# Attention and expert tower on one core: residual with tokens on partitions, routing per chunk, results scattered by token

**Profiler page.** How to read it: one execution, slowest core, us unless ns; L and a number is a source line. 1 busy time by engine, 2 the same in 40 slices (tenths; PEclk the granted TensorE clock), 3 DMA queues, 4 the chain that set the end, 5 groups by cost and what they waited for, 6 DMA issues and landing times. The chain is left out here.

```text
span 1799.5 us, 27070 instructions
## 1 busy us (share of the span) xinstructions
PE 1639.7 (91%) x8252; PEld 876.0 (49%) x8253; DVE 991.2 (55%) x2386; ACT 813.6 (45%) x1684; POOL 248.5 (14%) x417
## 2 busy tenths in 40 slices
PE   6997879999789993749999999999979999999999
PEld 3685646555378882413333333333444444444443
DVE  7544476625234443558888888887234444344443
ACT  4433333334245551314676677667513333333333
POOL 0000000000670515701421211111100000000000
PEclk9999999999989996858999999999969999999999
DMA  6000000032132321220210011000231122112300
GB/s 222 1 1 1 7 1 1 1 115 108 44 98 58 93 70 49 77 67 28 80 48 17 28 37 37 24 15 2 95 71 26 53 53 53 26 28 53 53 1 12
DMA packets 68219, 83.29 MB, mean 46 GB/s; under 512 B 9337, under 2 KB 52990, under 8 KB 66950
## 3 DMA queue, kind: packets, MB, share of 16 engines
q1 hardware_dynamic: 61478, 71.17, 13.8%
q0 software_dynamic: 4096, 8.40, 1.6%
q10 hardware_dynamic: 2536, 2.36, 0.4%
HBM read 58.50 MB, written 23.20 MB: 45 GB/s over the span
## 5 line engine op out<-in xcount | busy, mean ns | idle before, releaser
L1131 DVE TENSOR_TENSOR arena_b<-arena_b,arena_a 128x512 f32<-128x512 f32 x256 | 177.1, 693 | 274.5 <-ACT arena_b L1312 264.1
L1025 DVE TENSOR_REDUCE arena_b<-low 128x1 f32<-128x512 f32 x384 | 252.3, 686 | 55.9 <-PE low L1673 50.8
L1673 PE MATMUL low<-arena_a 96*128 96x512 bf16 (+3 forms) x640 | 227.8, 365 | 41.6 <-DMA arena_a<-qk_parts 29.2
L1286 ACT ACTIVATE arena_c<-high 128x512 f32<-128x512 f32 (+3 forms) x426 | 217.2, 540 | 96.2 <-PE high L1694 94.5
L1312 ACT ACTIVATE arena_b<-low,arena_b 128x512 f32<-128x512 f32 x192 | 131.7, 687 | 213.2 <-PE low L1774 213.2
L1774 PE MATMUL low<-xnT,arena_a 128*128 128x512 f32 x384 | 197.0, 596 | 0.8 <-DVE arena_c L1113 0.8
L1673 PEld LDWEIGHTS low<-arena_a 96*128 96x128 bf16 x640 | 64.6, 102 | 234.8 <-DVE arena_b L1025 108.5
L1706 PE MATMUL high<-arena_c,arena_b 128*32 128x512 f32 (+3 forms) x1280 | 156.1, 543 | 0.0
L1694 PE MATMUL high<-arena_a 99*128 99x512 bf16 (+3 forms) x426 | 149.6, 357 | 1.9 <-ACT arena_c L1286 1.8
L1286 ACT ACTIVATE arena_c<-low 128x512 f32<-128x512 f32 (+1 forms) x214 | 115.7, 541 | 60.6 <-PE low L1694 60.0
L1245 ACT ACTIVATE arena_b<-low,arena_b 128x128 f32<-128x128 f32 x320 | 91.2, 368 | 111.9 <-PE low L1608 111.9
(11 more groups left out here) (296 smaller groups left out, 2338.6 us busy)
## 6 DMA issues: line engine op xcount, KB each, us to landing
arena_a<-leaf_rows SPq DMA_DIRECT2D x8, 2048.0 KB, 14.5
arena_a<-in_w SPq DMA_DIRECT2D x4, 2048.0 KB, 19.1
arena_a<-qk_parts SPq DMA_DIRECT2D x28, 192.0 KB
xbuf<-arena_b SPq DMA_DIRECT2D x2, 2560.0 KB, 21.6
arena_b<-xbuf SPq DMA_DIRECT2D x80, 64.0 KB, 1.8
ybuf<-arena_b SPq DMA_DIRECT2D x80, 64.0 KB, 1.5
arena_a<-in_f SPq DMA_DIRECT2D x2, 2048.0 KB, 10.1
arena_a<-qk_parts SPq DMA_DIRECT2D x28, 128.0 KB
```

Source lines behind the costliest of these rows:

```text
L1025: nc.vector.tensor_reduce(got, bank[r % SB][:, 0:w], X, ALU.max).then_inc(bank_read, 1)
L1131: nc.vector.tensor_tensor(h, h, pbc[:, c % 2, k // KF, :], ALU.mult).then_inc(weighed, 1)
L1286: nc.scalar.activation(PT[:, n % WR, q0:CH], bank[SB + n % SB][:, q0:CH], ACT.Exp).then_inc(exp_done, 1)
L1673: nc.tensor.matmul(bank[r % SB][:, 0:w], QS[0:M_ROWS, u, qt * P:(qt + 1) * P], KS[0:M_ROWS, u, CH * s:CH * s + w], start=True, stop=True). ...
```

**Starting point.**

- median of 3 runs: 1801.62 us (1801.46 to 1804.37)
- the profiled execution's own time: 1801.19 us
- its span: 1799.5 us
- PE (TensorE matmul) busy: 1639.7 us, 91%
- PEld (weight load) busy: 876.0 us, 49%
- DVE (VectorE) busy: 991.2 us, 55%
- ACT (ScalarE) busy: 813.6 us, 45%
- POOL (GpSimd) busy: 248.5 us, 14%

**Task.**

```python
h = tok(x)
h = h + L0_attn(layernorm(h))        # landmark attention, 8 heads of 64, 64 landmarks, pinv, convolution over v, W_out
h = h + L0_ffn(layernorm(h))         # shared FFN + two banks of 8 experts, top-1 with capacity 1280
h = h + L1_attn(layernorm(h))        # causal attention, 8 heads of 16
h = h + L1_ffn(layernorm(h))         # 8 leaves, soft routing, all computed

def bank(x2):                        # one of the two banks of L0_ffn
    logits = x2 @ Wr + br
    probs  = softmax(logits)
    expert = argmax(probs)
    gate   = probs[expert]
    pos    = running count of earlier tokens with the same expert
    keep   = pos < 1280
    y      = gelu(x2 @ W1[expert] + b1[expert]) @ W2[expert] + b2[expert]
    return y * gate * keep
L0_ffn = gelu(x2 @ Ws1 + bs1) @ Ws2 + bs2 + bank_sp(x2) + bank_fq(x2)
```

**Change tried.** The residual `hN` lies in the same memory as `hT`, with 128 tokens on partitions and channels along the free axis. It is written chunk by chunk by the output projection of attention 0, which also transposes the old residual by a product with the identity. Normalisations 1 to 3 take mean and variance along the free axis (`bn_stats`, `bn_aggr`) and transpose the result. Normalisation 1, the router's logits, the choice of expert, the ranks and the row scatter run for each chunk inside the tile loop of attention 0, with a running count `acc`. Each expert now has 1280 fixed places in `xbuf`, and each row carries its token's number in a 129th word. Each expert block is written by one indirect DMA straight to the token's place in `ytok`, and is read back by plain DMAs. There are 8 row buffers where there were 4. The output of attention 1 is added to `hN` by GpSimd per chunk. The products of `P3T` and `V` are formed for each head alone (64 x 64) where they were formed for two heads at once. The clears of `xbuf` cover 15360 rows per bank where they covered 5120, and write the row number's word by DMAs of its own.

```diff
-XS = 4
+XS = 8
+ADD_AT, NORM_AT, TURN_AT, LOGIT_AT, PICK_AT, RANK_AT, PLACE_AT = 1, 2, 3, 4, 5, 6, 6
+def chunk_at(t, lag):
+    c, rest = divmod(t - OUT_LAG - lag, TC)
+    return c - 1 if rest == 0 and 1 <= c <= NC else None
+        hN = hT[:, :].rearrange("p (t d) -> p t d", t=NT)
...
+        def stats_dve(dve, n, c):
+            s = c % 2
+            for q in range(TC):
+                last = nc.vector.bn_stats(out=stats[:, s, q, :], in_=hN[:, TC * c + q, :])
...
+            for q in range(TC):
+                last = nc.vector.bn_aggr(out=mv[:, s, q, :], in_=stats[:, s, q, :])
+            last.then_inc(stat_ready, 1)
+        def scale_dve(dve, n, c, out):
...
+            nc.vector.reciprocal(ln_sd[:, s, :], ln_sd[:, s, :]).then_inc(dve_step, 1)
...
+            for q in range(TC):
+                last = nc.vector.tensor_scalar(out(q), hN[:, TC * c + q, :], mv[:, s, q, 0:1], ln_sd[:, s, q:q + 1],
+                                               ALU.subtract, ALU.mult)
...
@@ vector, the tile loop of attention 0
             for t in range(STEPS1 + 1):
+                if (c := chunk_at(t, NORM_AT)) is not None:
+                    scale_dve(dve, 1, c, xt1(c))
                 if t < NT:
                     soft1(t)
                 if 1 <= t <= NT:
                     norm1(t - 1)
-                c, g = divmod(t - OUT_LAG - 1, PR)
-                if c >= 1 and g == 0:
-                    add0(c - 1)
-            norm_dve(dve, 1)
+                if (c := chunk_at(t, ADD_AT)) is not None:
+                    add0(c)
+                    stats_dve(dve, 1, c)
+                if (c := chunk_at(t, PICK_AT)) is not None:
+                    pick(c)       # 9 instructions
+                if (c := chunk_at(t, PLACE_AT)) is not None:
+                    place(c)      # 7 instructions
...
@@ tensor, the output projection of attention 0 and the same loop
             def project1(c):
...
-                for g in range(PR):
-                    last = nc.tensor.matmul(bank[7][:, :], wout[:, g, :], OT[:, g, :], start=(g == 0), stop=(g == PR - 1))
+                for q in range(TC):
+                    o, t = bank[7][:, q * P:(q + 1) * P], TC * c + q
+                    for g in range(PR):
+                        nc.tensor.matmul(o, OT[:, g, q * P:(q + 1) * P], wout[:, g, :], start=(g == 0), stop=False)
+                    last = nc.tensor.matmul(o, hT[:, t * P:(t + 1) * P], ident[:, :], start=False, stop=True)
...
+                if (c := chunk_at(t, TURN_AT)) is not None:
+                    turn_xn(c)    # 4 transposes of 128 x 128
+                if (c := chunk_at(t, LOGIT_AT)) is not None:
+                    logits(c)     # 4 matmuls, 16 columns
+                if (c := chunk_at(t, RANK_AT)) is not None:
+                    ranks(c)      # 5 matmuls, 16 to 64 columns
...
@@ gpsimd
-            pool.wait_ge(routed, 1)
-            pool.wait_ge(xtm_copied, NC)
-            for k in range(BK):
-                for t in range(NT):
-                    pool.indirect_dma_start(out=xbuf[k].ap(), ...
+            pool.wait_ge(cleared, 16 * 3 * BK)
+            for c in range(NC):
+                pool.wait_ge(xt_ready, c + 1)
+                pool.wait_ge(routed, c + 1)
+                for k in range(BK):
+                    for t in range(TC * c, TC * (c + 1)):
+                        pool.indirect_dma_start(out=xbuf[k].ap(), ...
             for k in range(BK):
-                for s in range(XS):
-                    pool.wait_ge(yb_stored[s], 16 * ((k + 1) * NBLK // XS + 1))
-                for t in range(NT):
-                    pool.indirect_dma_start(out=ygt[:, t, k, :], out_offset=None, in_=ybuf[k].ap(), ...
+                for n in range(NBLK):
+                    s = n % XS
+                    pool.wait_ge(yb_ready, k * NBLK + n + 3)
+                    pool.indirect_dma_start(out=ytok[k].ap(), out_offset=bass.IndirectOffsetOnAxis(ap=ids[:, s:s + 1], axis=0),
+                                            in_=yb[:, s, :], in_offset=None).then_inc(yb_stored[s], 16)
...
+                elif kind == "add":
...
+                    nc.gpsimd.tensor_tensor(h, h, O[:, ts, 2 * g:2 * g + 2, :].rearrange("p t h c -> p t (h c)"), ALU.add).then_inc(added, 1)
...
@@ tensor, ahead of the expert blocks
+            shared_hidden(0)
+            ranks(NC - 2)
+            shared_hidden(1)
+            turn_xn(NC - 1)
+            shared_out(0)
+            logits(NC - 1)
+            shared_hidden(2)
+            ranks(NC - 1)
+            for c in range(1, NC):
+                shared_out(c)
+                if c + 2 < NC:
+                    shared_hidden(c + 2)
...
@@ vector, behind the expert blocks
+            for c in range(NC + 1):
+                if c < NC:
+                    dve.wait_ge(rows_loaded[c], 16 * (ALLB // XS + 1))
+                    for q in range(TC):
+                        last = weigh_expert(TC * c + q, 1, y1)
+                    then(last)
+                    stats_dve(dve, 2, c)
+                if c >= 1:
+                    scale_dve(dve, 2, c - 1, x2(c - 1))
+                if 3 <= c < CB + 3:
+                    first_projection(c - 3)
...
@@ sync and scalar, first head operands: sync has k = 0, scalar k = 1
-                for h in range(2):
-                    for k in range(2):
-                        load_head(sp, h, k, c * CH, (c + 1) * CH, first_loaded[c])
+                for h in range(2):
+                    load_head(sp, h, 0, c * CH, (c + 1) * CH, first_loaded[c])
```

More of the change, by code:

```diff
@@ L138, in schedule @@
                     later(tick + PV_LAG + COPY_LAG + OUT_AFTER, "out", c, None, None)
+                    later(tick + PV_LAG + COPY_LAG + OUT_AFTER + ADD_AFTER, "add", c, None, None)
         for kind, c, index, x in due.pop(tick, []):
@@ L157 @@
 CHUNK_OF_GROUP = {n: c for kind, c, n, x in ORDER if kind == "weigh"}
+GROUPS = len(CHUNK_OF_GROUP)
+ADDS = [CHUNKS[c] for kind, c, n, x in ORDER if kind == "add"]
+ADDED = [1 + max(n for n, (p, i) in enumerate(ADDS) if (p // GP, i) == divmod(c, CB)) for c in range(NC)]
 def tiles_of_group(n):
@@ L302, in tower @@
[L302 to L315, removed]
@@ L316, in tower @@
-        ybuf = [nc.dram_tensor(f"ybuf{k}", [SLOTS, P], F32, kind="Internal") for k in range(BK)]
-        zero = arena_b[:, 16000:16128]
+        experts = arena_b[:, 2640:2720].bitcast(I32)
+        blocks = arena_b[:, 2720:2800].bitcast(I32)
+        expert_of = experts.rearrange("p (k n) -> p k n", k=BK)
+        block_of = blocks.rearrange("p (k n) -> p k n", k=BK)
+        put_at = arena_b[:, 2800:2864].bitcast(I32).rearrange("p (k n) -> p k n", k=BK)
+        gate = arena_b[:, 2864:2928].rearrange("p (t k) -> p t k", k=BK)
@@ L320, in tower @@
+        zero = arena_b[:, 16000:16000 + P]
+        xbuf = [nc.dram_tensor(f"xbuf{k}", [ROWS + N, RW], F32, kind="Internal") for k in range(BK)]
+        ytok = [nc.dram_tensor(f"ytok{k}", [N + ROWS, P], F32, kind="Internal") for k in range(BK)]
         ab = arena_a[:, :].bitcast(BF16).rearrange("p (k u t) -> p k u t", k=2, u=RING)
@@ L407, in tower @@
         v1_cleared, qk_scaled = sem("v1_cleared"), sem("qk_scaled")
-        ones_set, pair_loaded = sem("ones_set"), [sem(f"pair_loaded{i}") for i in range(GP)]
+        pair_loaded = [sem(f"pair_loaded{i}") for i in range(GP)]
         first_loaded = [sem(f"first_loaded{i}") for i in range(CB)]
@@ L791, in _ @@
                         r = slice(64 * j, 64 * j + 64)
-                        last = nc.vector.tensor_scalar(W[r, k, r], bank[6 + k % 2][r, r], r3[r, k:k + 1], None, ALU.mult)
+                        last = nc.vector.tensor_scalar(W[r, k, r], bank[6 + k % 2][r, 0:64], r3[r, k:k + 1], None, ALU.mult)
                     last.then_inc(w_ready, 1)
@@ L843, in share @@
+                then(nc.vector.tensor_tensor(h, h, bs2.unsqueeze(1).to_broadcast([P, TC, P]), ALU.add))
                 shared[0] += 1
-            def wide(ap, n=TG):
-                return ap.unsqueeze(2).to_broadcast([P, n, E])
-            def const(lo, n):
-                return cr[:, lo:lo + n]
-            mx, cand, esum, ginv, pos, base, slot, keep, dst = (rs[:, i, :] for i in range(9))
-            nb, sbk, ends = rs[:, 9, 0:16], rs[:, 10, 0:16], rs[:, 11, 0:16]
-            dve.wait_ge(loaded1, 16 * 8)
@@ new lines, in _ @@
+            before = scratch[:, 160:288]
+            e4 = scratch[:, 288:608].rearrange("p (n e) -> p n e", e=E)
+            f4 = scratch[:, 608:928].rearrange("p (n e) -> p n e", e=E)
+            nb, starts, ends, left = (scratch[:, 928 + 16 * i:944 + 16 * i] for i in range(4))
+            esum, line = scratch[:, 992:1056], scratch[:, 1056:1056 + NBLK]
+            dve.wait_ge(prefix_ready, NC)
+            then(nc.vector.tensor_tensor(cmp, bank[6][:, 128:128 + w].unsqueeze(2).to_broadcast([P, w, CAP // P]),
@@ L892, in _ @@
             then(last)
```

(116 more changed lines are left out.)

535 lines of the change are left out of this document (295 added, 240 removed).

**Predicted.** TensorE was taken as the limit inside attention 0's tile loop. The sum was 1801.6 - 3 (expert start) - 53 (last block to attention 1) - 12 (attention 1 to last FFN) = 1733.6, say 1734 us, range 1700 to 1775.

**After the run.** New time over old: 0.9696, so faster.

| | before | after |
|---|---|---|
| median of 4 runs | 1801.54 us | 1751.34 us (1745.44 to 1753.22) |
| ratio to before, 95% interval | | 0.9696 (0.9647 to 0.9745) |
| span of the profiled execution | 1799.5 us | 1751.4 us |
| PE, DVE, ACT, POOL busy | 1639.7, 991.2, 813.6, 248.5 us | 1589.2, 1044.9, 812.3, 277.9 us |

What follows compares the result with a forecast made beforehand.

Steps and rivals of the forecast that it cites:

- Attention 0's loop grows by about 40 us: Attention 0's tile loop: some 31 us more TensorE work over eight chunks, plus 10 us waiting on VectorE, ending near 430.
- The expert loop starts 3 us earlier: Ahead of the expert loop: most scatters hidden, about 64 us of shared FFN remains, so experts begin near 494.
- Eight buffers gain nothing on balance: Expert loop: eight buffers save a few loop turns, which weighing bank 0 in the last blocks gives back.
- Between the last block and attention 1, 53 us less: Last block to attention 1's steady start: plain loads, same-pass normalisation and two-queue head loads leave about 50 of 103 us.
- From attention 1 to the last FFN, 12 us less: Attention 1's end to the last FFN, 62 us before: 12 less without transposes and additions, and with shorter normalisation.

**Why the prediction was right, and which of its steps was not.**

The forecast was 1734 us in a range of 1700 to 1775, faster; measured were 1751.3 us, ratio 0.9696 (0.9647 to 0.9745). Direction and range held; the gain was 50 us where 68 were forecast. The main cause of the gain is the way the second bank's expert results come back. In the kernel before, GpSimd issued 32 indirect gathers (40 us) when the expert loop ended, and its other work, a 14 us fill and the remainders of attention 1's head operands (f32 values less their bf16 parts), came behind them. In the kernel after, each block is scattered by token during the loop, and plain DMAs read it back. With only those gathers put back into the kernel after it took 1782.0 us, 31 of the 50 us, and the stretch from the last expert block to attention 1's scores was 113.9 us, as long as before (112.3), where the change makes it 85.2. The other changes in that stretch, the shorter normalisation and the head loads on two queues, were not tried alone.

**Attention 0's loop grows by about 40 us.** Right: from its first to its last projection, seven chunks, it grew by 41.7 us. Forecast for each chunk were 3.9 us of TensorE work and 1.25 of waiting. TensorE's busy time on this way rose from 119.18 to 146.60 us, which is 3.9 a chunk; since the granted clock was 0.98 where it had been 1.00, a part of that is the clock. Its waiting rose from 1.8 to 16.1 us, 2.0 a chunk, all for VectorE.

**The expert loop starts 3 us earlier.** It started at the same time, 499.98 against 499.96 us. The 3 us were counted from the end of the last scatter's issue at 496.6 us, to a start at 494; the loop before began only when those rows had landed, so that a start at 494 would have been 6 us earlier. The mechanism was right: the wait for scattered rows (13.94 us) goes, and the shared FFN sets the start. The FFN took 65.8 us behind attention 0's loop where 64 were forecast, and that loop ended near 433 where 430 were forecast. So, by the traces, the normalisation, routing and scatter per chunk, the larger part of the change, bring nothing by themselves: attention 0 ends 43.7 us later, the way from there to the FFN's end is 30.6 us shorter, and the wait of 13.94 us is gone. With all scatters moved behind the routing the expert loop started only 3.9 us later and the kernel took 1756.2 us. No run put the routing itself back behind the loop.

**Eight buffers gain nothing on balance.** The expert loop took 178.1 us where it took 183.2, 5 less. How those 5 us divide between fewer loop turns and other things was not tried.

**Between the last block and attention 1, 53 us less.** This is the step that failed. It was read from 685.76 to 788.97 us, 103 us, of which about 50 were to be left. Measured by the last block and the first scores, the stretch went from 112.3 to 85.2 us: 27 less, half of the forecast. To the first reduction of the steady stretch, the end that the forecast used (788.97 us before, 750.31 after), it is 34 less, but behind that point attention 1 now stops once more, for 6.29 us. The 85.2 us that were left, where about 50 were forecast as a whole, are 15.5 until the first rows are weighed, 41.2 of normalisation and projections, and 28.5 from there to the scores. Two things in them had not been reckoned with. First, GpSimd's fill now starts as the expert loop ends, and VectorE's cast beside it took 13.80 us where it took 0.23. VectorE finishes nothing until the fill ends at 693.5, 9.6 us after its rows are there. With the fill half as long, and nothing else changed, the kernel took 1742.5 us, and the way from the fill's start to the first products for the row maxima was 6.6 us shorter. The Trainium skill, in "SBUF — State Buffer", section "Who interferes with whom", says that VectorE and GpSimd share a port pair by an exclusive lock, and that casts and tensor-scalar operations can need it when their operands meet its conditions. The traces agree: a cast took 13.80 us beside the fill of 13.75, and a group of tensor-scalar operations 14.63 beside the fill of 13.86, where it otherwise takes 1.11 or 1.12. In the kernel before the fill ran beside VectorE's three-operand and tensor-tensor work, which kept its pace (1.14 and 0.68 us), so the cost could not be seen there. GpSimd's subtractions for the remainders, which now run beside the pass, slow it too: a scaling took 2.88 us beside one where it otherwise takes 1.12.

The second is the tail of small DMAs. From the end of the normalisation at 734.8 us to the first scores at 763.3 another 28.5 us pass, in which the two queues issue the pieces of the head operands: the sync queue has 24 of them open over 34.81 us, and the row of maxima that the scores wait for goes out behind them, at 757.3 us. The length for which these 24 are open is not itself the price: with the projections behind the normalisation they were open for 24.37 us only, and the row of maxima still went out at 757.6 us and the scores started at 764.8. What the loads and their order cost was read from the traces and not tried by itself, so how the missing 26 us divide stays open beyond the 6.6 us of the fill.

**From attention 1 to the last FFN, 12 us less.** It was 16.2 us less. With the additions put back into that stretch it was 5.8 us longer, which leaves 10.4 us for the transposes and the shorter normalisation.

Counted by the steps, the misses add up: 3 us less at the start of the expert loop, 5 more in it, 26 less behind it, 4 more at the end, in all 20 of the 20 us between the forecast and measured differences of the spans (68 and 48 us).

**What to carry to other kernels.**

Hidden work is worth only what was waited for: two banks of scatters went into a TensorE-bound loop, and what it could save was a wait of 13.94 us, while the work moved with them made that loop end 44 us later and what stood behind it 31 us shorter. An engine that issues gathers costs twice: the consumer waits for the rows (17.6 us with the gathers put back), and all that stands behind them in the issuing engine's program comes later by nearly their whole issue time of 40 us, here 38 us for the operands of the next stage. Two costs on the same path are not always parts of each other: halving the fill gained 5.8 us with the gathers and 6.5 without, and the gathers cost 29 us with either fill. When work moves, look at what now runs beside the long GpSimd instructions: a VectorE cast or scaling of less than 1.2 us may last as long as they do.

**What the runs showed of the hardware that had not been expected.**

A fill of 3 partitions by 16384 16-bit elements took 13.75 us, and of 8192 32-bit elements over the same bytes 6.92 us: its time went with the number of elements, not of bytes.

A VectorE cast lasted 13.80, 6.98 and 0.23 us, with the long fill, the short fill and no fill beside it. When GpSimd subtracted two tensors, VectorE's group of four three-operand additions took 2.92 us where it takes 1.13, and its group of four scalings 2.88 us where it takes 1.12.

Short f32 products cost hardly more than their columns: a chunk's projection took 4.7 us in 20 products of 128 columns (428.60 to 433.34), against 3.7 us in four of 512. That is a ratio of 1.28, and the columns, 2560 to 2048, are 1.25.
